# Reordered start and respread batch pieces in a fused attention and expert layer

### What does this kernel compute?

```python
def attn(x):                       # 4 batches, N = 1024, 16 heads, head size 8
    qkv = x @ qkv_w.T + qkv_b
    q, k, v = split_heads(qkv)
    q = q * cos + rotate_half(q) * sin
    k = k * cos + rotate_half(k) * sin
    p = softmax(q @ k.T * 8 ** -0.5)
    return merge_heads(p @ v) @ proj_w.T + proj_b

def ffn(x):
    chosen = argmax(x @ gate_w.T)              # one of 8 experts for each token
    return x + x @ expert_w[chosen].T

x = x + attn(layernorm(x))
x = x + ffn(layernorm(x))
```

### Which lines change?

The weights are transposed ahead of the rotary tables, and the tables are made in halves, the second one between the two late projections. A small exponential on ScalarE stands ahead of its first copy. GpSimd's late rotation also waits for the first half's low parts. The first queries come one half-bank at a time. The load of a next batch goes from 120 to 96 turns ahead of it (for the third batch from turn 8 to 32), the ones of the second stack go from SyncE to ScalarE's queue, and nearly every turn in turn_of is another.

```diff
-T_VALUES0, T_EXPERTS0, T_TAIL0 = (3, 5, 7, 9), (13, 15), 17
-T_FIRST_K1, T_FIRST_Q1 = 5, 11
+T_VALUES0, T_EXPERTS0, T_TAIL0 = (3, 5, 7, 9), (15, 17), 18
+T_LATE_HIGH, T_LATE_MIDDLE = (3, 9), (4, 11)
+T_FIRST_K1, T_FIRST_Q1 = 6, 13
...
-    turns = {"load": (-120,), "stats": (-32, -31, -30, -29), "root": (-27,), "xn": (-25, -13), "xt": (-19, -11, 1, 7),
-             "qk": (-3, 13, 25, 55), "turned": (-2, 14, 26, 56), "rope": (2, 19, 39, 61), "split": (8, 28, 51, 71), "v": (45, 53, 57, 61), "stack": (76,)}
-    early = {("load", 0): 0, ("stats", 0): 2, ("stats", 1): 3, ("stats", 2): 4, ("stats", 3): 5, ("root", 0): 9, ("xn", 0): 10, ("xn", 1): 13,
-             ("xt", 0): 15, ("xt", 1): 16, ("xt", 2): 18, ("xt", 3): 20, ("qk", 0): 19, ("turned", 0): 19, ("qk", 1): 21, ("turned", 1): 21,
-             ("rope", 0): 23, ("split", 0): 26, ("rope", 1): 29, ("split", 1): 35, ("qk", 2): 37, ("turned", 2): 38}
+    turns = {"load": (-96,), "stats": (-44, -38, -30, -22), "root": (-15,), "xn": (-13, -10), "xt": (-7, -5, 25, 27),
+             "qk": (-3, 13, 29, 45), "turned": (-2, 14, 30, 46), "rope": (7, 19, 51, 71), "split": (22, 39, 54, 83), "v": (57, 59, 61, 77), "stack": (87,)}
+    early = {("load", 0): 0, ("stats", 0): 4, ("stats", 1): 5, ("stats", 2): 7, ("stats", 3): 8, ("root", 0): 17, ("xn", 0): 18, ("xn", 1): 21,
+             ("xt", 0): 23, ("xt", 1): 25, ("xt", 2): 29, ("xt", 3): 31, ("qk", 0): 27, ("turned", 0): 28, ("qk", 1): 33, ("turned", 1): 34,
+             ("rope", 0): 33, ("split", 0): 36, ("rope", 1): 39, ("split", 1): 42, ("qk", 2): 43, ("turned", 2): 44, ("rope", 2): 49, ("split", 2): 53, ("qk", 3): 55, ("turned", 3): 56}
...
 def score_ring():
 
+    yield "weights",
     for n in range(2):
-        yield "table", n
-    yield "weights",
+        yield "table", n, 0
     yield "xt", 0, 0
     yield "xt", 0, 1
-    for qk in (1, 0):
-        yield "late qk", qk
-    yield "first q", 0
+    yield "late qk", 1
+    for n in range(2):
+        yield "table", n, 1
+    yield "late qk", 0
+    for a in range(2):
+        yield "first q", 0, a
     for t in range(END):
         if t == T_FIRST_Q1:
-            yield "first q", 1
+            for a in range(2):
+                yield "first q", 1, a
...
-                if t == T_FIRST_K1 + 5:
-                    sp.wait_ge(s_mfree, M_AT["first k", 1, 1] + 1)
-                    place_ones(sp, 1)
...
-            pool.wait_ge(s_sfree, S_AT["table", 1] + 1)
+            pool.wait_ge(s_sfree, S_AT["table", 1, 1] + 1)
+            pool.wait_ge(s_lo0, 2)
...
+            nc.scalar.activation(warm[:, :], sign[:, :], ACT.Exp)
...
+            def table_half(half):
+                for n, table in enumerate((cos_t, sin_t)):
+                    src = filled_with("table", n, half)
+                    nc.scalar.activation(table[:, half * HALF:(half + 1) * HALF].rearrange("p (c r) -> p c r", r=BLOCK), src[:, 0:HALF].rearrange("p (r c) -> p c r", r=BLOCK),
+                                         ACT.Copy, scale=sign[:, 0:1] if n else 1.0).then_inc(s_sfree, 1)
+
+            table_half(0)
...
                 for n, qk in enumerate((1, 0)):
-                    if t == (1, 6)[n]:
+                    if t == T_LATE_HIGH[n]:
                         act.wait_ge(s_rope1, n + 1)
                         nc.scalar.activation(split_sb[:, qk, 0, HALF:N], rc1[:, qk, 0, :], ACT.Copy).then_inc(s_hi1, 1)
-                    if t == (2, 8)[n]:
+                    if t == T_LATE_MIDDLE[n]:
                         act.wait_ge(s_res1, n + 1)
                         nc.scalar.activation(split_sb[:, qk, 1, HALF:N], rc1[:, qk, 1, :], ACT.Copy).then_inc(s_mid1, 1)
                 if t == T_FIRST_Q1:
                     first_q(1)
+                    act.wait_ge(s_mfree, M_AT["first k", 1, 1] + 1)
+                    place_ones(act, 1)
                 for n in range(4):
                     if t == T_VALUES0[n]:
...
+
+            def table_half(half):
+                for n in range(2):
+                    to = fill_s("table", n, half)
+                    mm(to[:, 0:HALF], sel, tables[:, n, :].rearrange("p (r c) -> p r c", c=GROUPS_C)[:, :, half * GROUPS_C // 2:(half + 1) * GROUPS_C // 2], start=True, stop=True).then_inc(s_sfull, 1)
+
+            pe.wait_ge(s_sel, 1)
+            pe.wait_ge(s_tables, 32)
+            table_half(0)
...
+                    project(fill_m("qk", qk, a)[:, :], qk, a, 0).then_inc(s_mfull, 1)
             late_qk(1)
-            project(fill_m("qk", 0, 1)[:, :], 0, 1, 0).then_inc(s_mfull, 1)
+            table_half(1)
             late_qk(0)
             pe.wait_ge(s_pick, 2)
-            first_k(0)
-            first_q(0)
-            pe.wait_ge(s_mfree, M_AT["first k", 0, 1] + 1)
-            pe.wait_ge(s_sfree, S_AT["first q", 0] + 1)
+            for a in range(2):
+                first_k(0, a)
+                first_q(0, a)
 
```

More of the change, by code:

```diff
@@ L217, in layer_kernel @@
         sign = sb("sign", [P, 1])
+        warm = sb("warm", [P, 1])
         zeros = sb("zeros", [P, PAIR, 2, UT])
@@ L680, in v_copy @@
                 nc.scalar.activation(v_nat[:, b % 2, 2 * n:2 * n + 2, :].rearrange("p t d -> p (t d)"), src[:, 0:2 * P], ACT.Copy).then_inc(s_sfree, 1)
[L682 to L685, removed]
             src = filled_with("weights")
@@ L705, in first_q @@
             def first_q(f):
-                src = filled_with("first q", f)
-                nc.scalar.activation(q_st[:, 1, f, 0:2, :], src[:, :].rearrange("p (a n) -> p a n", a=2), ACT.Copy).then_inc(s_sfree, 1)
+                for a in range(2):
+                    src = filled_with("first q", f, a)
+                    nc.scalar.activation(q_st[:, 1, f, a, :], src[:, 0:HALF], ACT.Copy).then_inc(s_sfree, 1)
             high_first(0, 1)
@@ L966, in values @@
                 ins.then_inc(s_sfull, 1)
[L968 to L974, removed]
             pe.wait_ge(s_wqkv, 32)
@@ L1004, in picked, with first_k, first_q @@
                 return ins
-            def first_k(f):
-                for a in range(2):
[L1008 to L1018, removed]
+            def first_k(f, a):
+                picked(fill_m("first k", f, a)[:, :], 1, a, f).then_inc(s_mfull, 1)
+            def first_q(f, a):
+                picked(fill_s("first q", f, a)[:, 0:HALF], 0, a, f).then_inc(s_sfull, 1)
+            for qk in (1, 0):
+                for a in range(2):
+                    project(fill_m("qk", qk, a)[:, :], qk, a, 0).then_inc(s_mfull, 1)
             late_qk(1)
-            project(fill_m("qk", 0, 1)[:, :], 0, 1, 0).then_inc(s_mfull, 1)
+            table_half(1)
             late_qk(0)
             pe.wait_ge(s_pick, 2)
-            first_k(0)
-            first_q(0)
-            pe.wait_ge(s_mfree, M_AT["first k", 0, 1] + 1)
-            pe.wait_ge(s_sfree, S_AT["first q", 0] + 1)
+            for a in range(2):
+                first_k(0, a)
+                first_q(0, a)
             def max_of(t, j):
@@ L1036, in max_of @@
                     pe.wait_ge(s_stack[par], 16 * LOADS * (b // 2 + 1))
+                if t < 2 and j == 1:
+                    pe.wait_ge(s_mfree, M_AT["first k", 0, t] + 1)
+                    pe.wait_ge(s_sfree, S_AT["first q", 0, t] + 1)
                 if t == TURNS // 2 and j == 1:
@@ L1039, in max_of @@
                 if t == TURNS and j == 1:
-                    pe.wait_ge(s_sfree, S_AT["first q", 1] + 1)
+                    pe.wait_ge(s_sfree, S_AT["first q", 1, 1] + 1)
                 to = fill_m("max", t, j)
@@ L1048, in _ @@
                         max_of(t, j)
[L1050 to L1053, removed]
+                for a in range(2):
+                    if t == T_FIRST_K1:
+                        first_k(1, a)
+                    if t == T_FIRST_Q1:
+                        first_q(1, a)
                 for n in range(4):
```

### What did one profiled run look like?

The page is one execution under the profiler, slowest core; times in us unless marked ns, Lnnn a source line. Parts: engine busy times, 40 slices in busy tenths (PEclk is TensorE's granted clock), DMA queues, the critical chain, the costliest instruction groups (busy, mean ns, idle before and its releaser), DMA issues.

```text
span 851.3 us, 14464 instructions
## 1 busy us (share of the span) xinstructions
PE 775.7 (91%) x4972; PEld 259.9 (31%) x4972; DVE 700.5 (82%) x1322; ACT 604.6 (71%) x792; POOL 389.4 (46%) x531
## 2 busy tenths in 40 slices
PE   7685699999999999989999999999999999999976
PEld 3231122222333233323333233323232333333324
DVE  3784488999989898989988998998999999999303
ACT  2321477776887787877877788877787878878861
POOL 5450534425465756444654747342424242424352
PEclk9765699999999999999999999999999999999997
DMA  4235101354230202354011102454201011011110
GB/s 107 34 53 78 39 14 21 46 75 76 39 65 15 65 1 59 50 87 73 27 40 39 40 4 64 50 94 59 46 8 37 17 31 24 26 28 26 34 38 14
DMA packets 49624, 37.18 MB, mean 44 GB/s; under 512 B 20632, under 2 KB 42912, under 8 KB 49552
## 3 DMA queue, kind: packets, MB, share of 16 engines
q1 hardware_dynamic: 48688, 35.87, 23.1%
q10 hardware_dynamic: 864, 0.39, 0.2%
HBM read 15.16 MB, written 2.40 MB: 21 GB/s over the span
## 4 chain that ended last, share of the span: by engine, by line
PE 73%; DVE 13%; issue 4%; ACT 4%; DMA 3%; SPq 2%; POOL 1%; ACTq 0%; DVEq 0%; POOLq 0%
PE ps_o L1161 25%; PE ps_m L1042 17%; PE ps_s L1126 13%; DVE mx L927 10%; PE ps_s L1109 8%; ACT prob L798 2%; DMA den<-o_sb 1%; DMA q_st<-ms_t 1%; PE ps_s L1084 1%; PE ps_s L1092 1%; PE ps_s L965 1%; PE ps_m L1169 1%; SPq L338 1%; PE ps_s L973 1%; ACT rc L766 1%
## 5 line engine op out<-in xcount | busy, mean ns | idle before, releaser
L927 DVE TENSOR_REDUCE mx<-ps_m 128x1 f32<-128x512 f32 x1024 | 638.5, 682 | 81.4 <-PE ps_m L1042 81.0
L798 ACT ACTIVATE prob<-ps_s 128x1024 f32<-128x1024 f32 x512 | 504.7, 1022 | 67.2 <-PE ps_s L1126 52.2
L1042 PE MATMUL ps_m<-k_st,q_st 48*128 48x512 bf16 x1024 | 255.7, 393 | 29.7 <-DVE mx L927 27.6
L1161 PE MATMUL ps_o<-prob,v_ring 128*32 128x512 f32 x2048 | 273.6, 606 | 0.1
L1126 PE MATMUL ps_s<-q_st,k_st 51*128 51x512 bf16 x1024 | 224.2, 386 | 23.8 <-DMA q_st<-ms_t 17.9
L1042 PEld LDWEIGHTS ps_m<-k_st,q_st 48*128 48x128 bf16 x1024 | 73.2, 94 | 325.2 <-DVE mx L927 282.3
L646 POOL TENSOR_TENSOR zm<-z_t,oh_bc 128x1024 f32<-128x1024 f32 x30 | 86.3, 2902 | 19.2 <-DMA oh_bc<-max_rows 19.2
L1109 PE MATMUL ps_s<-ew_t,zm 128*128 128x128 f32 x480 | 86.5, 306 | 4.0 <-POOL zm L646 4.0
L654 POOL TENSOR_TENSOR x<-x,e_sb 128x256 f32<-128x256 f32 x45 | 32.8, 729 | 114.0 <-ACT e_sb L784 111.7
L784 ACT ACTIVATE e_sb<-ps_s 128x128 f32<-128x128 f32 x120 | 33.3, 278 | 72.0 <-PE ps_s L1109 70.5
L1126 PEld LDWEIGHTS ps_s<-q_st,k_st 51*128 51x128 bf16 x1024 | 51.0, 93 | 83.0 <-issue 30.1
(11 more groups left out here) (129 smaller groups left out, 486.2 us busy)
## 6 DMA issues: line engine op xcount, KB each, us to landing
oh_bc<-max_rows SPq DMA_DIRECT2D x15, 512.0 KB, 3.9
q_st<-split_sb SPq DMA_DIRECT2D x96, 64.0 KB
k_st<-split_sb SPq DMA_DIRECT2D x48, 128.0 KB
rc<-rc SPq DMA_DIRECT2D x48, 64.0 KB, 2.0
xres<-in_L_attn_x SPq DMA_DIRECT2D x32, 64.0 KB, 2.3
out<-x SPq DMA_DIRECT2D x31, 64.0 KB, 2.2
a_raw<-o_sb SPq DMA_DIRECT2D x60, 32.0 KB
a_rden<-rden_t SPq DMA_DIRECT2D x15, 128.0 KB
```

Source lines behind the costliest of these rows:

```text
L798: nc.scalar.activation(prob[:, s % SLOTS, :, :].rearrange("p a q -> p (a q)"), src[:, :], ACT.Exp, scale=SCALE).then_inc(s_sfree, 1)
L927: nc.vector.tensor_reduce(mx[:, hq % 2, j, a, tile, half_k:half_k + 1], src[:, :], AX.X, ALU.max).then_inc(s_mfree, 1)
L1042: mm(to[:, :], q_st[rows, par, half, 2 * hg + a, tile * P:(tile + 1) * P], k_st[rows, par, 2 * hg + a, half_k * HALF:(half_k + 1) * HALF], ...
L1161: ins = mm(ps_o[i * CG:(i + 1) * CG, :], v_ring[:, g % 2, tile, i, :], prob[:, (v + i // 2) % SLOTS, i % 2, :], start=tile == 0, stop=tile ...
```

### How fast was the old version?

| | before |
|---|---|
| median of 3 runs | 855.29 us (850.61 to 856.82) |
| profiled execution | 853.14 us, span 851.3 us |
| TensorE busy | 775.7 us (91%) |
| VectorE busy | 700.5 us (82%) |
| ScalarE busy | 604.6 us (71%) |
| GpSimd busy | 389.4 us (46%) |
| granted clock, 0 to 21 / 21 to 43 / 43 to 64 us | 1.00 / 0.77 / 0.66 |
| granted clock, 64 to 85 / 85 to 106 / 106 to 128 us | 0.50 / 0.62 / 1.00 |

### What did the forecast say?

It took VectorE's row maxima and TensorE as nearly full from turn 24, with the gain ahead of that. First scores 19 us earlier, +4.5 us and -2 us for moved pieces gave -16.5 us: 838 us, range 828 to 848.

### Faster or slower?

The kernel now needs 1.8% more time.

The changed kernel takes 869.55 us, median of four runs (867.70 to 875.28), beside 856.06 us (850.61 to 857.31): a ratio of 1.0181, 95% interval 1.0116 to 1.0247. It is slower, by 1.2 to 2.5%; 838 us were forecast. The profiled execution took 875.28 us, the slowest of the four, with a span of 873.5 us.

The account below looks back on a forecast made before the run.

Parts of the forecast that it names:

- that part has little to give: From turn 24 on: two row maxima of 0.68 us per turn on VectorE and about as much TensorE work, both nearly full.
- The side it called slower: Last split (turn 83) and stack from turn 87 leave too little; waits of 8 us or more at three edges, 862 us; 0.05.
- The front: Before the first scores: TensorE's 16.91 us idle shrinks as SyncE's load moves; first scores at about 74, 19 us earlier.
- 47 us of transfer: At the start: 36 stack loads, 3.07 MB at 60 to 74 GB/s, 43 to 48 us, running from near 26 us.
- Weights ahead of tables, and the subtractions: Before the first stack: some 3 us off the 7.18 us table step, subtractions no longer stretched; stack starts near 26, not 31.
- The moved pieces: Four token transposes and two projections enter the full stretch, +4.5 us; pieces no longer sharing a turn with an expert piece, -2 us.

### Why was the prediction wrong?

**The main cause.** A batch's stack is the 36 DMAs that copy its queries and keys to where the scores read them. The change issues a next batch's stack from turn 87 instead of 76, so its key loads, 128 KB each, are in the DMA engines just when two small transfers must get through: the inverted softmax denominators (turns 96 and 99) and the row maxima that the scores of turn 104 need (turn 100). The store of the denominators then took 10 us to land (4.4 us before, among query loads of 64 KB), SyncE waited for it with the maxima behind it, and TensorE stood idle for about 10 us at each of three batch edges (9.67, 10.14 and 10.28 us). The stretch of 16 turns around each edge grew from 23 to 24 us to 35 to 36 us, 35.4 us over the three. Moving that one turn in the kernel before cost 31.4 us (884.87 for 853.51); putting stack, last split and last rotation back in the kernel after gave 834.28 us, 35 us less than 869.55. With 8 KB instead of 128 KB in each key load of the last two batches, which leaves most of their keys out, at the same turns and in the same order, the two stretches in question fell to 22.8 and 22.2 us, while the one with whole loads in the same execution took 34.0 us.

**The step that failed: behind turn 24 "that part has little to give".** The prediction took the stretch from turn 24 on as full and therefore settled, and asked only what each moved piece costs on TensorE. Its sum has no term for the late stack; alone it cost 31.4 us. It treated the stack as something that must be complete by turn 128, and found six turns between its last issue and its use. That deadline was never the problem: TensorE has no gap of 2 us or more there. What mattered is what else is in flight while the stack goes through, some 40 to 48 us or 30 turns at the 65 to 78 GB/s of these stretches: wherever the stack is put, it covers the small transfers of those turns. At turn 76 those 30 turns had the lighter query loads, 64 KB each, around turn 96 to 100; at turn 87 the key loads, twice as heavy for the same issue time of 0.65 us. One row of before held a hint: the first maxima, issued at 83.03 us, landed some 8 us later behind stack loads. The prediction used this number at the start of the kernel and not at the three other places where the same loads meet the same kind of transfer.

**The side it called slower.** The prediction named a slower outcome, a wait of 8 us or more at each of three batch edges and 862 us, and gave being slower a chance of 0.05. Size and number of the waits were close to right and the place was wrong: turn 104, where scores need their maxima, not turn 128, where the stack is first used. A mechanism that needed only the stack to be late was given the chance; the one that needed only traffic in common was not seen.

**The front: right in cause, and nearly right in size.** SyncE did sit 18.4 us on a load that waited for the second batch's normalising. Moving that load alone made the kernel before 1.4% faster (841.23 us, ratio 0.9864), and brought the first scores from 92.95 to 79.94 us. The forecast for the whole change was 74. Its profiled execution, the slowest of four, measured 79.33; two other profiled executions with the same start, those with the stack put back and with the smaller key loads, measured 74.43 and 77.55. The prediction took 47 us of transfer as one piece from 26 us on. In the slowest execution the transfer began at 27.10 us, but the key loads could only be issued from 41.24, after their low parts, so 2.36 MB were left for the 38 us from there (62 GB/s). In the fastest these times were 25.46 and 36.91. The transfer's size was put a little low: the 36 loads are 3.15 MB, not 3.07, and 60 to 74 GB/s make 43 to 52 us of it, not 43 to 48.

**Weights ahead of tables, and the subtractions.** Transposing the weights first and keeping GpSimd off VectorE's subtractions were to bring the stack forward by 5 us. It started at 27.10 instead of 30.99 us in the slowest execution and at 25.46 in the fastest, so 3.9 to 5.5 of them came. VectorE's two subtractions that took 3.42 us together took 0.68 and 0.69 us. How much of this reached the first row maximum depends on the execution: in the slowest it started only 0.55 us earlier than before (34.81 for 35.36) and the first 16 turns took as long as before (61.9 for 62.0 us), in the fastest it started at 30.10 and they took 56.8. The granted clock from 20 to 30 us was 0.81 in the slowest and 1.00 in the fastest, and the last four projections ahead of the first keys took 3.78 and 1.98 us. Why the clock fell in one and not in the other stays open.

**The moved pieces.** A cost of 4.5 us and a gain of 2 us were forecast. The 27 stretches of 16 turns away from the front and the edges came out 2.5 us shorter in sum, so the other pieces together did not cost the 2.5 us net that were forecast; no run separates the two terms. Everything but the late stack, last split and last rotation is worth 2.3% (834.28 us, 0.9766 of before), 19 us where the whole sum said 16.5: without the term that it lacked, the sum was about right, partly because two misses cancel: the front gave less than the 19 us counted for it (12 to 17.5), and the pieces cost less than 2.5.

### What carries over to other kernels?

A bulk transfer has no free place, only neighbours: before moving one, list the small latency-bound transfers that will be in flight in the time that it needs (bytes over measured rate), not only its own deadline. In a queue that issues in order, a small store followed by a wait for it turns a backlog into a stall of everything behind, 7.5 us here. Moving the row maxima alone to another queue shortened the three edges by only 1.1 to 4.7 us while the backlog itself stayed, and the kernel did not get faster (877.12 us); fewer bytes beside them, or lighter loads in that window, took the stall away.

### What did the runs show of the hardware?

Two transfers of 6 KB, issued on ScalarE's queue while SyncE's queue moved stack loads, were used 12.6 us after the first issue began, 11.1 us after the second issue ended. The Trainium skill, page "DMA: Bandwidth & Descriptors", section "Issuing engines are not separate DMA queues", says that DMAs from all issuing engines end on the same 16 DMA engines and interleave there, so that another queue saves only issue time. The runs agree: an issue 10 us earlier brought 4.3 us. Why the small ones did not get through sooner by interleaving was not tried.

While the stack moved, the mean DMA share stood between 0.55 and 0.58 and the rate between 75 and 78 GB/s in all three edges; from the windows of the kernel after (PE, PEld, DVE, ACT, POOL busy us and instructions, granted clock, DMA share, GB/s):

```profile
195.00:205.00 10.00, 0.40 (x4) 0.09 (x1) 1.73 (x3) 1.20 (x2) 0.72 (x1) 0.59 0.55 76
205.00:215.00 10.00, 9.93 (x46) 3.18 (x50) 5.11 (x15) 4.73 (x7) 0.72 (x1) 0.55 0.57 75
403.00:413.00 10.00, 9.98 (x46) 3.17 (x50) 5.17 (x15) 4.77 (x7) 0.72 (x1) 0.55 0.57 78
600.00:610.00 10.00, 10.00 (x53) 2.96 (x54) 5.19 (x12) 5.89 (x8) 1.23 (x3) 0.68 0.58 78
```

A share of 0.55 reads like room to spare, but in these stretches the stack loads went no faster. The same page of the Trainium skill, section "Why a DMA increments its semaphore by 16 and not by 1", says that a DMA is spread over the largest number of engines, up to 16, that divides the leading sizes of both its sides. By that page a stack load, which reads 64 partitions and writes 8, would use 8 of the 16, and the share near one half agrees; which engines were busy, no run here shows.

The second surprise is in the same rows: after the idle stretches the granted clock averaged 0.55, 0.55 and 0.68 (0.50 is 1.2 GHz, 1.00 is 2.4 GHz) over the 10 us that followed, although TensorE was busy for 9.93 us or more of them. Each stall was dearer than the wait alone: a wait of 9.67, 10.14 and 10.28 us lengthened its 16 turns by 11.44, 11.92 and 12.08 us. That the lower clock makes this difference fits, but no run separates it.
